# Attention and expert kernel: inputs laid out for their matmuls, value projection on two column halves, tile loop written out

**Trace summary.** How to read it: one execution, slowest core, us unless ns; L and a number is a source line. 1 busy time by engine, 2 the same in 40 slices (tenths; PEclk the granted TensorE clock), 3 DMA queues, 4 the chain that set the end, 5 groups by cost and what they waited for, 6 DMA issues and landing times.

```text
span 250.9 us, 5318 instructions
## 1 busy us (share of the span) xinstructions
PE 218.2 (87%) x1582; PEld 167.3 (67%) x1582; DVE 151.7 (60%) x582; ACT 137.7 (55%) x411; POOL 93.2 (37%) x120
## 2 busy tenths in 40 slices
PE   2989999999999999989754997998987758997993
PEld 1878888878878887887643873565544435585872
DVE  0167484877978787889854532655554534524694
ACT  3385869697878878794446012554544434522131
POOL 9000006104528072545576750445445433630000
PEclk9999999999999999999995697999999999998899
DMA  5999999999998826311794005479999993229971
GB/s 144 310 302 234 237 176 259 384 421 405 287 270 223 210 90 197 102 69 40 211 284 112 9 2 158 129 225 324 311 305 300 297 303 129 74 77 399 419 276 69
DMA packets 44726, 55.04 MB, mean 219 GB/s; under 512 B 4421, under 2 KB 40443, under 8 KB 44706
## 3 DMA queue, kind: packets, MB, share of 16 engines
q1 hardware_dynamic: 39746, 39.80, 58.2%
q0 software_dynamic: 4960, 14.99, 16.4%
HBM read 34.25 MB, written 22.76 MB: 227 GB/s over the span
## 4 chain that ended last, share of the span: by engine, by line
PE 53%; DMA 15%; DVE 14%; issue 6%; POOL 6%; SPq 3%; ACT 2%; DVEq 0%; POOLq 0%; ACTq 0%
PE VO L460 12%; PE QK L460 10%; PE tB L460 7%; PE SC L460 7%; POOL slot_rows L429 6%; PE PX L460 6%; DMA late<-slot_rows 4%; DMA wdn_r<-in_L_ffn_down_proj 4%; DMA slot_rows<-rows,slot_u 4%; DVE x1T_all L1241 3%; DMA choice_rows<-soft,dest 3%; PE X L460 2%; PE tA L722 2%; DVE Sst L1252 2%; PE tB L722 1%
## 5 line engine op out<-in xcount | busy, mean ns | idle before, releaser
L429 POOL DMA_INDIRECT slot_rows<-rows,slot_u x48 | 48.6, 1013 | 45.9 <-ACT rows L769 30.4
L451 POOL DMA_INDIRECT choice_rows<-soft,dest x32 | 31.2, 974 | 43.1 <-DVE dest L1233 35.0
L460 PEld LDWEIGHTS QK<-xT,wgu_r 128*128 128x128 f32 x128 | 16.9, 207 | 0.6 <-DMA wgu_r<-in_L_attn_Wk 0.2
L460 PE MATMUL QK<-xT,wgu_r 128*128 128x128 f32 x128 | 17.1, 291 | 0.0
L460 PE MATMUL SC<-wgu_r,Kbd 128*128 128x256 f32 x64 | 15.3, 381 | 1.4 <-DVE sgT L992 0.7
L460 PE MATMUL QK<-wgu_r,Sst 128*64 128x192 f32 x128 | 14.6, 351 | 2.0 <-DMA wdn_r<-in_L_ffn_down_proj 2.0
L460 PE MATMUL VO<-wgu_r,Sst 128*64 128x192 f32 x128 | 13.9, 338 | 1.4 <-DMA wdn_r<-in_L_ffn_down_proj 1.4
L460 PE MATMUL VO<-wgu_r,xTd 128*128 128x256 f32 x64 | 15.1, 379 | 0.0
L460 PEld LDWEIGHTS VO<-wdn_r,wgu_r 128*64 128x64 f32 x256 | 13.9, 138 | 1.5 <-issue 1.3
L460 PE MATMUL VO<-wdn_r,wgu_r 128*64 128x32 f32 x256 | 14.8, 224 | 0.0
L769 ACT ACTIVATE wdn_r<-VO 64x256 f32<-64x256 f32 x32 | 12.1, 378 | 4.1 <-PE VO L460 3.8
(11 more groups left out here) (177 smaller groups left out, 547.8 us busy)
## 6 DMA issues: line engine op xcount, KB each, us to landing
wgu_r<-in_L_ffn_gate_up_proj SPq DMA_DIRECT2D x32, 384.0 KB, 7.5
wdn_r<-in_L_ffn_down_proj SPq DMA_DIRECT2D x32, 192.0 KB, 8.8
wgu_r<-choice_rows SPq DMA_DIRECT2D x8, 768.0 KB, 9.2
slot_rows<-filler SPq DMA_DIRECT2D x1, 4384.0 KB, 24.3
late<-slot_rows SPq DMA_DIRECT2D x32, 137.0 KB, 6.2
choice_rows<-zeros POOLq DMA_DIRECT2D x4, 768.0 KB, 15.8
choice_rows<-zeros POOLq DMA_DIRECT2D x2, 1536.0 KB, 13.7
x_in<-in_L_attn_x SPq DMA_DIRECT2D x8, 128.0 KB, 5.0
```

Of the source, the lines that this page charges most:

```text
L429: pool.indirect_dma_start(slots, bass.IndirectOffsetOnAxis(ap=slot_u[par][:, k:k + 1], axis=0), rows[par][:, :], None, bounds_check=last_slot,
L451: pool.indirect_dma_start(parts, bass.IndirectOffsetOnAxis(ap=dest[q][:, :], axis=0), eo[q][:, :], None, bounds_check=last_part, oob_is_er ...
L460: return pe.matmul(o, a, b, start=start, stop=stop, skip_group_check=True)
```

**Timings so far.**

| | us |
|---|---|
| median of three runs | 252.66 |
| lowest, highest | 251.16, 256.16 |
| profiled execution: span from first to last instruction | 250.9 |

**Task.**

```python
# x: 2 x 512 tokens of 256 values; 16 heads of 16; chunks of 64 tokens
q, k, v = heads(x @ Wq), heads(x @ Wk), heads(x @ Wv)
gk = heads(log_sigmoid(x @ Wg1 @ Wg2 + bg2) / 16)
Gc = cumsum(chunked(gk), axis=3)
# per chunk: A = tril(Qh Kh^T); o = qg S + A V; S = S * exp(glast) + Ks^T V
o = o * rsqrt(mean(o * o, -1) + EPS) * norm_w
o = (o.reshape(B, L, 256) * silu(x @ Wgate)) @ Wo
x = layernorm(x + o)
scores = softmax(x @ gate_w.T); topk_w, topk_idx = top_k(scores, 6)
# per expert, at most 64 tokens: hid = silu(g) * u with [g, u] = gx @ gate_up_proj[e]
routed = scatter_add(hid @ down_proj[e] * weight)
shared = silu(x @ shared_gate_w.T) * (x @ shared_up_w.T) @ shared_down_w.T
x = layernorm(x + routed + shared)
```

**Modification.**

- The host hands the inputs in other layouts (`laid_out`): tokens also transposed (`xT`), projection weights with their rows on partitions so that each partition reads one run, the router's and shared expert's weights already transposed, `norm_w` tiled to a column, and the weights of an expert pair in one run per partition (3072 bytes instead of four runs of 768, and 2048 instead of two of 1024).
- `x_in`, `xTd`, `t_x`, `ev_x`, `t_weights`, `keep_weights` and the raw weight buffers are gone. `xT` holds all eight tiles; tile 0 is loaded first, tiles 1 to 7 in one DMA.
- SP's list of loads is in another order. The eight small loads of `norm_w` are one. The first weights of the experts wait for `qk` of tile m-3 where they waited for `xTp` of tile m-2.
- `values` multiplies 64 tokens at a time, once onto rows 0 to 63 and once onto rows 64 to 127: all 256 columns where chunk and half agree (`a == h`), only the 128 columns that `ev_v` reads there where they do not.
- `t_o` waits for `y` of the tile before where it waited for `xT`; `logits` of tile 0 waits for the router's and shared weights.
- `run_tiles` has no hardware loop: all steps are written out.

```diff
+        "xT": tokens.reshape(NT, P, KC, P).transpose(3, 0, 2, 1),
...
+        "gup": gup.reshape(NP, 2, KC, P, 2 * I).transpose(0, 3, 1, 2, 4),
+        "down": down.reshape(NP, 2, I, HID).transpose(0, 2, 1, 3),
...
-        def run_tiles(eng, body):
-
-            for i in range(-2, 2):
-                body(i, i % 2)
-            with eng.Fori(1, NT // 2 - 1) as h:
-                body(h * 2, 0)
-                body(h * 2 + 1, 1)
-            for i in range(NT - 2, NT + 2):
+        def run_tiles(body):
+
+            for i in range(-2, NT + 2):
                 body(i, i % 2)
...
-                sp.dma_start(wgu_r[:, at, :, :], gup[2 * q:2 * q + 2].rearrange("e (c p) n -> p (e c) n", p=P))\
-                    .then_inc(d_w[at], 16)
-                sp.dma_start(wdn_r[0:I, at, :, :], down[2 * q:2 * q + 2].rearrange("e p n -> p e n")).then_inc(d_w[at], 16)
+                sp.dma_start(wgu_r[:, at, :, :], gup[q].rearrange("p e c n -> p (e c) n")).then_inc(d_w[at], 16)
+                sp.dma_start(wdn_r[0:I, at, :, :], down[q]).then_inc(d_w[at], 16)
...
                 if m < NT:
-                    sp.wait_ge(s["xTp"], m - 1)
-                    load_x(m, m % 2)
+                    sp.wait_ge(s["qk"], m - 2)
...
             def scores(m, par):
                 pe.wait_ge(s["kbd"], m + 1)
                 pe.wait_ge(s["qbd"], m + 1)
-                if first(m):
-                    pe.wait_ge(s["rawE"], 2)
...
             def t_o(m, par):
                 pe.wait_ge(s["of"], m + 1)
-                if alive(m + 2, NT):
-                    pe.wait_ge(s["xT"], m + 3)
+                if alive(m - 1, NT):
+                    pe.wait_ge(s["y"], m)
...
                 for a in range(2):
                     for c in range(KC):
-                        last = mm(VO[:, a * HID:(a + 1) * HID], xTd[:, 2 * c + a, :, :].rearrange("p h t -> p (h t)"),
-                                  wv[:, c, :], c == 0, c == KC - 1)
+                        tokens = xT[:, m, c, a * C:(a + 1) * C]
+                        for h in range(2):
+                            o, w = VO[h * C:(h + 1) * C, a * HID:(a + 1) * HID], wv[:, c, :]
+                            if a != h:
+                                o, w = (t.rearrange("p (u h d) -> p u h d", h=2, d=D)[:, :, h, :] for t in (o, w))
+                            last = mm(o, tokens, w, c == 0, c == KC - 1)
...
-                if alive(i + 2, NT):
-                    t_x(i + 2, par)
                 if start:
-                    t_weights()
                     t_k(i + 1, 1 - par)
```

More of the change, by code:

```diff
@@ L145, in build @@
         gx = late[:, 0:GXR * ROW].rearrange("p (g n) -> p g n", g=GXR)
-        x_in = [sb(f"x_in{b}", [P, HID]) for b in range(2)]
-        xT = sb("xT", [P, KC, P])
-        xTd = sb("xTd", [P, KC * 2, 2, C])
+        xT = sb("xT", [P, NT, KC, P])
         low = sb("low", [LOWR + 1, P])
@@ L239, in build @@
         s = {}
-        for n in ("ident cst w_low w_val w_gate w_qk w_out raw nw xall fill zero pre prefilled wo_ready low1 "
-                  "rawT rawE xTp xT lowp low Vp V zp qk absd expd lnd gk Dc ex ab kh qh kbd khTp Kt sc am fc Pp T0 T1 U "
+        for n in ("ident cst xT0 xT w_low w_val w_gate w_qk w_out w_ffn nw xall fill zero pre prefilled wo_ready low1 "
+                  "lowp low Vp V zp qk absd expd lnd gk Dc ex ab kh qh kbd khTp Kt sc am fc Pp T0 T1 U "
                   "og sq sigm qbd ms msl rs sgt on of oTp oT Wop y mv vs vl rst x1 x1Tp x1T x1c x1Tc lgp lg mx ix nmx es idx oh "
@@ L333, in _, with load @@
-            sp.wait_ge(s["xTp"], 2)
-            load_x(3, 1)
+            def load(t, w, n):
+                sp.dma_start(t, w).then_inc(s[n], 16)
+            load(xT[:, 0, :, :], xT_in[:, 0, :, :], "xT0")
+            load(wg1[:, :, :], Wg1, "w_low")
+            load(wg[:, :, :], Wgate, "w_gate")
+            load(wg2[:, :], Wg2, "w_gate")
+            load(wq[:, :, :], Wq, "w_qk")
+            load(wk[:, :, :], Wk, "w_qk")
+            load(cst[:, C_ID + P:C_END], consts[:, C_ID + P:C_END], "cst")
@@ new lines, in _ @@
+            load(wv[:, :, :], Wv, "w_val")
+            load(ident, consts[:, C_ID:C_ID + P], "ident")
+            load(xT[:, 1:NT, :, :], xT_in[:, 1:NT, :, :], "xT")
+            load(wo[:, :, :], Wo, "w_out")
+            load(nw_col[:, :], norm_w, "nw")
+            load(x_all[:, :, :], x, "xall")
+            load(gwT[:, :, :], gate_wT, "w_ffn")
+            load(sT[0][:, :, :], sg_wT, "w_ffn")
+            load(sT[1][:, :, :], su_wT, "w_ffn")
+            load(sdT[:, :, :], sd_wT, "w_ffn")
@@ L489, in t_k @@
                 pe.wait_ge(s["qh"], m + 1)
+                if first(m):
+                    pe.wait_ge(s["ident"], 16)
                 for c in range(KC):
@@ L523, in low_rank @@
                 for c in range(KC):
-                    last = mm(QK[0:LOWR, HID:HID + P], wg1[:, c, :], xT[:, c, :], c == 0, c == KC - 1)
+                    last = mm(QK[0:LOWR, HID:HID + P], wg1[:, c, :], xT[:, m, c, :], c == 0, c == KC - 1)
                 last.then_inc(s["lowp"], 1)
@@ L574, in state @@
                 pe.wait_ge(s["V"], m + 1)
-                if first(m):
-                    pe.wait_ge(s["rawE"], 4)
                 if alive(m - 1, NT):
@@ L621, in logits @@
                 pe.wait_ge(s["x1T"], m + 1)
+                if first(m):
+                    pe.wait_ge(s["w_ffn"], NFFN)
                 if alive(m - 1, NT):
```

121 lines of the change are left out of this document (35 added, 86 removed).

**Predicted.** PE bounds the tile stage, PE and the DMA engines in turn the pair stage, a serial chain the start. 1.8 + 3.6 + 0 + 0.6 + 4.4 = 10.4 us less makes 242.3 us; range 237.0 to 248.0.

**After the run.** New time over old: 0.9597, so faster.

The changed kernel takes 241.88 us (median of four runs, 241.01 to 244.56), the kernel before 253.69 beside it: a ratio of 0.9597, 95% interval 0.9539 to 0.9656. Two later comparisons of the same two kernels gave 0.9591 (0.9482 to 0.970) and 0.9572 (0.9492 to 0.9651). The profiled spans are 250.9 and 240.9 us. The work of the host in laying out the inputs lies outside this time. Some executions of most kernels take over 1.5% longer than the fastest of the same kernel; the ratios leave them out, the medians do not.

The account below looks back on a forecast made before the run.

Parts of the forecast that it names:

- The start: Up to the first scores: earlier low-rank and gate projections, no wait for weight copies; gain 1.8 us, bounds 1.2 and 2.4.
- the place of the query and key weights in SP's list: At the start: these weights, moved up three places, are covered by the gate and decay products; no cost taken.
- The tile steps: Tile stage without `t_x`: 0.79 us in each of steps 2 to 5, 0.2 in steps 0 and 1; 3.6 us.
- the loop written out removes register work and a branch: Tile stage: writing out the hardware loop saves work for which PE shows no hole, so it gains nothing.
- `t_x` with its wait: Tile steps 2 to 5: removing the token transposes and their wait for `y` saves 0.79 us a step.
- that rival: Tile steps: x1 or the key copy replaces `y` as the limit, 3.2 us less gain, 245.5 us; chance 0.10.
- The value projection: Tile stage: 16 instructions on halves take 1.64 to 1.7 us against 1.73 before; gain taken as zero.
- The term for the changes of width: In the value projection: two added changes of output width, 0.17 us of idle weight loader each, 0.34 together.
- The rival of halves in a row: Value projection: its halves run one after the other, 1.2 us more on seven tiles, 250.7 us; chance 0.08.
- The tail: End of the tile stage: GpSimd's dispatch of tile 6 comes sooner with weights in longer runs; 0.6 us, bounds 0 and 1.05.
- The long runs: Pair stage: expert weights in longer runs move at 350 GB/s, between 292 and 405; gain 4.4 us, bounds 0 and 7.4.
- The rival of held-up scatters: Pair stage: long runs on SP's queue delay GpSimd's scatters, making the kernel slower, 264.7 us; chance 0.06.

Follow-up runs that it names:

- the repeat: The changed kernel and the changed kernel with expert weights back in runs of 768 and 1024 bytes, compared again on one chip: 244.10 and 248.21 us.
- two of the edits here: Changed kernel with the last five pairs' weights held until tile 4's scatters landed, 244.51 us; changed kernel with twelve result buffers instead of six, 244.17 us.

**Why the prediction was right, and where its steps missed.**

**The start** was right for these two traces, 1.8 us, low-rank at 3.40, first scores at 15.31, and the gate product at 4.99 where 5.0 was taken. It was read from one execution, though. In the three other profiles with the old layout of the inputs the scores start at 18.87, 19.33 and 19.64 us; in all three PE waits 0.5 to 0.8 us for the key weights, and the value projection lasts 2.40 to 3.01 us instead of 1.89. So the place of the query and key weights in SP's list, which the prediction took as covered and put at nothing, was not covered in three of four traces; that the forecast of 1.8 was met rests on the one trace it was read from. With the new layout every one lies between 15.31 and 15.97. Against those three the start gains 3 to 4 us. That would fit the medians, which fell by 10.3 to 11.9 us in three comparisons, where the traces show 10.0; the medians can't be divided by stage, so this is not shown.

**The tile steps** gave 4.5 us, not 3.6, and two misses lie in that. The step that failed is "the loop written out removes register work and a branch, for which I find no hole on PE, so nothing": it is worth 0.27 to 0.32 us in each of steps 2 to 4, 0.18 in step 1 and 0.09 in step 5, 1.2 us in all. I looked for holes that the profile gives to a releaser, passed over the loader's 0.16 to 0.18 us without one, and compared no step inside the loop with one outside. `t_x` with its wait was taken at 0.79 and is worth 0.65 to 0.70, since 0.13 of the hole was the loop's; all its steps together are 3.0 us by the run with the transposes back, and 3.3 as what is left of 4.5 less 1.2, where 3.6 was taken. (In its sum 16 times 0.108 ends at 94.73 and not at 94.75, which changes nothing.) Nothing took its place at x1 or the key copy, so that rival fell.

**The value projection** was costed at nothing, which is what it gives: 3.53 us before and after from the state product to the queries in step 5 (3.55 in step 4 before). Products beside each other and changes of width were the right two terms, and their sum was as taken: less the 0.96 and 0.86 that lie around the projection before (step 4), 3.53 leaves 1.71 us, where 1.64 to 1.7 was worked out. The term for the changes of width was a little small: the loader is idle 0.33 us at the first and 0.22 at the second (step 5), where 0.17 was taken for each. The rival of halves in a row fell with the run that has all columns.

The rule cited from the Trainium skill, page "TensorEngine Tiling (Array Packing)", section "Key Properties", that a change of tiling drains the engine, agrees with the trace: the projection begins 1.07 us behind the state product, where 0.96 was the distance before, and the queries 0.97 behind the output projection instead of 0.86. With the 1.30 of the products alone, 0.41 us a tile of the 1.71 goes to the changes and to what the halves lose beside each other.

**The tail** was expected to give 0.6 and gave -0.2 in these traces. The step failed at "with those in longer runs it should come sooner": from the last issue of tile 4 to ScalarE's copy of tile 6's rows passed 7.2 us before (122.09 to 129.31) and 7.8 after (115.78 to 123.55). In all four profiles with short runs it is 6.9 to 7.5 us, in the eight with long runs and the weights not held back 6.8 to 8.5. The place was right (holding the weights back brought the copy 3.3 us sooner), the gain from their run length is not there. Over executions this stretch varies by more than the term: from the state product of tile 7 to the first load of the slots it takes 33.5 to 35.0 us in three executions of the changed kernel and 33.9 to 35.1 in four of the kernel before and its variants. So the 0.6 can be neither found nor excluded in the total of this stretch.

**The long runs** were put at 4.4 us, and the pair stage gained 4.0. That looks like a hit and is partly luck. The mechanism is right, but the rate was mis-sized: at full share 316 GB/s, not the 350 taken between 292 and 405, which makes 2.9 us, 3.1 by the packets themselves, and 1.8 to 3.4 of pair stage at equal clock. The rest of the 4.0 goes with the clock: PE kept its full clock at the start of the stage in the profile after (wait for the first slots 0.7 us) and not in the one before (1.8 us). Whether the long runs themselves shorten that first wait is open: 0.7, 0.7 and 1.4 us in the changed kernel against 1.8 and 1.8 with short runs, but 1.1 us with short runs in the kernel before with the loop written out.

The other rule cited from the Trainium skill, page "DMA: Bandwidth & Descriptors", section "Specifications", that transfers from 512 bytes on reach the full rate, would have made this part zero. The measurement decides against it for this stretch: 282 against 316 GB/s with runs of 768 and 1024 bytes against 3072 and 2048, and ratios whose intervals do not overlap in the repeat (0.9726 and 0.9572).

**The rival of held-up scatters** fell: the median landing to `choice_rows` went from 6.4 to 6.1 us.

The total came out near because a gain that was left out (the loop, 1.2) stands against terms counted too large (the tail by 0.8, `t_x` by 0.3, the pair stage by 0.4 and by more at an equal clock).

**What to carry to other kernels.**

Compare a step inside a hardware loop with the same step written out, start to start: register and branch work shows in no busy time and in no named wait, at most as a short hole of the weight loader without a releaser, and it was a quarter of what the tile steps gained. Put a transfer's run length on the list of things that a DMA-bound stage can still win, and size it from rates at full share in that stage, not from another stage's traffic. Read a term from two or more executions where a clock or an early load decides it, and ask of a wait that an edit removes to whom it is handed: two of the edits here only renamed or moved it.

**What was unexpected of the hardware.**

- A first wait of 1.2 to 2.2 us for slot rows was followed by a stretch at the lower of the two clocks (0.50, 1.2 GHz, from 150 to 154 us above); where it was 0.7 to 1.1 the clock stayed at 1.00, but for one kernel with 1.4 in two waits. These are fourteen profiles, in which nobody set the length of the wait, so that the wait brought the clock down is argued and not shown. Between 1.00 and 0.79 in the table lie 2.1 us of pair stage with long runs and 2.6 with short.
- The last stage has two lengths in all these kernels, 24.6 to 24.9 and 26.2 to 26.5 us. In the first execution of the changed kernel and in the repeat:
```profile
214.40:240.90 26.50, 21.11 (x92) 16.30 (x90) 17.17 (x37) 5.97 (x19) 0.00 (x0) 0.93 0.71 278
```
```profile
214.80:239.70 24.90, 19.49 (x92) 15.15 (x90) 17.17 (x37) 6.01 (x19) 0.00 (x0) 1.00 0.76 295
```
The work is the same, 92 products; PE is busy 1.6 us longer at a mean clock of 0.93. Before and after compared here both fell in the longer one, so it cancels.
- The landing of one early write of 4.4 MB came at 37.8 to 38.5 or at 40.5 to 41.0 us in executions with the new layout, and when late it cost the tile stage 0.3 to 0.7 us through three engines. Why it lands late was not tried.
